# Ternary chunks by GpSimd, a magnitude sum by VectorE and squares two blocks later in a macaron block

### Which function is being tuned?

```python
def ternarize_weights(w):
    gamma = jnp.mean(jnp.abs(w))
    return jnp.sign(jnp.round(w / (gamma + EPS))) * gamma

def bitlinear(x, w):
    xn = layer_norm(x)
    x_hat = xn + jax.lax.stop_gradient(absmax_quant(xn) - xn)
    w_hat = w + jax.lax.stop_gradient(ternarize_weights(w) - w)
    return jnp.einsum('bsd,od->bso', x_hat, w_hat)

def _L0_ffn_ref(x, w_fc, w_proj):        # w_fc 2048 x 512, w_proj 512 x 2048
    h = bitlinear(x, w_fc)
    h = jax.nn.gelu(h, approximate=False)
    return bitlinear(h, w_proj)

# x is 2 x 2048 x 512
x = x + 0.5 * _L0_ffn_ref(_layernorm(x), w_fc, w_proj)
x = x + _L0_attn_ref(_layernorm(x), W, b)
x = x + 0.5 * _L0_ffn_ref(_layernorm(x), w_fc, w_proj)
```

### What was edited?

Chunk 3 of the first quarter of `wf`, chunks 2 and 3 of its second quarter, and chunk 3 of the first quarter of `wp` (each 128 rows by 512 columns) are made ternary by GpSimd, in three instructions each (two comparisons and a subtraction); VectorE makes the rest of these pieces in two. VectorE makes its half of the second `wf` quarter before its magnitude sums, and sums chunk group 3 of `wp`, which ScalarE did in block 0. The threshold of `wp` and its first ternary piece come one block earlier on VectorE, ahead of the low half of block 1. ScalarE does the square of a block of tile 0 two blocks later. The waits and counts follow. (`D` is 512, `DC` is 4.)

```diff
--- before.py
+++ after.py
@@ -164,6 +164,7 @@
         wp_st = [X[:, 2 * SUB:4 * SUB, :], region(2048, 4096).rearrange("p (c d) -> p c d", d=D)]
         WT_st = X[:, 6 * SUB:8 * SUB, :]
+        low_g, high_g = region(7176, 256, F16), region(7432, 256, F16)
         ut = region(4104, 2048, F16).rearrange("p (r h d) -> p r h d", r=4, h=2)
         ut_rows = region(4104, 2048, F16).rearrange("p (r k) -> p r k", r=4)
@@ -239,6 +240,7 @@
         thr_f = sem("thr_f")
         low_ready, sign_ready = sem("mask_ready"), sem("sign_ready")
         tern_f, tern_p = sem("tern_f"), sem("tern_p")
+        tern_g, mask_g = sem("tern_by_gpsimd"), sem("masks_by_gpsimd")
         tsum_ready, tsum_saved = sem("tsum_ready"), sem("tsum_saved")
         u_chain, u_scale, u_hi, u_lo = (sem(n) for n in ("u_chain", "u_scale", "u_hi", "u_lo"))
@@ -492,7 +494,7 @@
             def load_WT(c):
                 if c == 0:
-                    pool.wait_ge(tern_f, 7)
+                    pool.wait_ge(tern_f, 6)
                 pool.dma_start(WT_st[:, c, :], WT_v[:, c, :]).then_inc(s_WT[c // 2], 16)
             def ln_pow_F(k):
@@ -560,9 +562,26 @@
             for i in range(SUB):
                 pool.wait_ge(ln_v["F"], i + 1)
                 nc.gpsimd.tensor_copy(hl0[:, 0, i, 0:D], (vb if i < 2 else ub)[:, i % 2, :]).then_inc(ln_hi["F"], 1)
+
+            def ternary_g(k, j, src, dst):
+
+                if k > 0:
+                    pool.wait_ge(tern_g, k)
+                ts(low_g, src, theta[:, j, 1:2], None, ALU.is_lt).then_inc(mask_g, 1)
+                ts(high_g, src, theta[:, j, 0:1], None, ALU.is_gt).then_inc(mask_g, 1)
+                pool.wait_ge(mask_g, 2 * k + 2)
+                tt(dst, high_g, low_g, ALU.subtract, saturate=False).then_inc(tern_g, 1)
+
+            pool.wait_ge(thr_f, 2)
+            ternary_g(0, 0, wf_st[:, DC - 1, 0:D], wf_quarter(0)[:, 1, 1, :])
+            for c in range(2):
+                ternary_g(1 + c, 0, wf_st[:, 2 + c, D:2 * D], wf_quarter(1)[:, 1, c, :])
             pool.wait_ge(s_wp[3], 16)
             load_x(2)
             load_x(3)
+            pool.wait_ge(thr_p, 3)
+            ternary_g(3, 1, wp_st[0][:, 3, :], wp[:, 3, :])
+            pool.wait_ge(tern_g, 4)
             rows_F(1)
             rows_F(2)
             pool.wait_ge(tern_p, 2)
@@ -583,7 +602,10 @@
                 wait(pe, gelu_done, s - 1)
                 pe.wait_ge(x0_saved, i + 1)
                 for c in range(DC):
-                    pe.wait_ge(tern_f, c + 1 if j == 0 else DC + j)
+                    if j < 2 and c >= (DC - 1, 2)[j]:
+                        pe.wait_ge(tern_g, c - DC + 2 if j == 0 else c)
+                    else:
+                        pe.wait_ge(tern_f, c + 1 if j == 0 else DC - 1 + j)
                     for h in range(2):
                         last = nc.tensor.matmul(H[s % 2][:], xT0[:, DC * h + c, i * P:(i + 1) * P],
                                                 wf_quarter(j)[:, c // 2, c % 2, :],
@@ -638,6 +660,8 @@
                 u = SUB * n + i
                 if n == 0:
                     pe.wait_ge(tern_p, j + 1)
+                    if j == 0:
+                        pe.wait_ge(tern_g, 4)
                 wait_turned_g(pe, Q)
                 first, last_q = (j == 0, j == 3) if n == 0 else (s % 8 in (0, 1), s % 8 in (6, 7))
                 if first and n > 0:
@@ -806,8 +830,8 @@
             def first(b):
                 if b == 4:
-                    pe.wait_ge(abs_act, 5)
-                    pe.wait_ge(abs_dve, 4)
+                    pe.wait_ge(abs_act, 4)
+                    pe.wait_ge(abs_dve, 5)
                     nc.tensor.matmul(A[0][:, 0:4], ones32[:], absum[:, 1, 0:4], start=True, stop=True
                                      ).then_inc(total_ready, 1)
                 if b == 6:
@@ -942,9 +966,12 @@
                 for s in range(STEPS):
                     gelu(0, s)
                     high(0, s)
-                    square(0, s)
+                    if s >= 2:
+                        square(0, s - 2)
                     hooks(s)
                     rows(0, s, False, False, True)
+                square(0, STEPS - 2)
+                square(0, STEPS - 1)
             def hidden(Q, G=None):
@@ -979,7 +1006,7 @@
             def sign(k):
                 if k > 0:
-                    act.wait_ge((tern_f, tern_p)[k - 1], (DC + 3, 3)[k - 1])
+                    act.wait_ge((tern_f, tern_p)[k - 1], (DC + 2, 3)[k - 1])
                 else:
                     act.wait_ge(thr_p, 3)
                 j = min(k, 1)
@@ -1011,8 +1038,6 @@
             act.wait_ge(scal, 5)
             def first(b):
-                if b == 0:
-                    abs_sum_p(3)
                 if b in (6, 8, 10):
                     sign((6, 8, 10).index(b))
@@ -1509,7 +1534,9 @@
                         low16.rearrange("p (h c) d -> p h c d", h=2), tern_f)
             def ternary_p(i):
-                ternary(1, wp_st[i // 2][:, 4 * (i % 2):4 * (i % 2) + 4, :], wp[:, 4 * i:4 * i + 4, :], low16, tern_p)
+                w = 3 if i == 0 else 4
+                ternary(1, wp_st[i // 2][:, 4 * (i % 2):4 * (i % 2) + w, :], wp[:, 4 * i:4 * i + w, :], low16[:, 0:w, :],
+                        tern_p)
             def abs_sum(c, a, w, k):
                 dve.wait_ge(s_wf[c], 16)
@@ -1536,7 +1563,7 @@
             V.tensor_scalar(theta[:, 0, 1:2], gam[:, 0:1], -0.5 * MEAN, -0.5 * EPS_BIT, ALU.mult, ALU.add
                             ).then_inc(thr_f, 1)
             dve.wait_ge(thr_f, 2)
-            for c in range(DC):
+            for c in range(DC - 1):
                 ternary(0, wf_st[:, c, 0:D], wf_quarter(0)[:, c // 2, c % 2, :], low16[:, 0, :], tern_f)
@@ -1550,8 +1577,9 @@
                 V.tensor_reduce(absum[:, 1, c:c + 1], wp_st[1][:, 4 * (c - 2):4 * (c - 2) + 4, :], AX.XY, ALU.add,
                                 apply_absolute_value=True).then_inc(abs_dve, 1)
+            ternary(0, wf_st[:, 0:2, D:2 * D], wf_quarter(1)[:, 0], low16[:, 0:2, :], tern_f)
             abs_sum_p(2)
-            ternary_f(D, D)
+            abs_sum_p(3)
             dve.wait_ge(scal, 5)
             def first(b):
@@ -1561,7 +1589,7 @@
                 if b == 7:
                     ternary_signed(0, wf_st[:, :, 3 * D:4 * D].rearrange("p (h c) d -> p h c d", h=2), wf_quarter(3),
                                    sign16.rearrange("p (h c) d -> p h c d", h=2), tern_f)
-                if b == 1:
+                if b == 0:
                     dve.wait_ge(total_ready, 2)
                     V.tensor_reduce(gam[:, 1:2], A[0][:, 0:4], AX.X, ALU.add).then_inc(scal, 1)
                     dve.wait_ge(scal, 6)
@@ -1571,8 +1599,8 @@
                                     ).then_inc(thr_p, 1)
                     V.scalar_tensor_tensor(cs[:], gam[:, 1:2], MEAN, cs[:], ALU.mult, ALU.mult).then_inc(thr_p, 1)
                     dve.wait_ge(thr_p, 3)
-                if b in (1, 5):
-                    ternary_p((1, 5).index(b))
+                if b in (0, 5):
+                    ternary_p((0, 5).index(b))
                 if b in (9, 11):
                     i = (9, 11).index(b)
                     ternary_signed(i + 1, wp_st[1][:, 4 * i:4 * i + 4, :], wp[:, 4 * (i + 2):4 * (i + 2) + 4, :], sign16, tern_p)
```

### What did one profiled run look like?

One profiled execution on the slowest core, in us unless ns is written; L12 is line 12 of the kernel. 1 busy time (PEld: TensorE's weight loads), 2 busy tenths in 40 slices (PEclk: granted clock), 3 DMA queues, 4 the chain that ended last, 5 costly groups with the idle time before them and its releaser, 6 DMA issues.

```text
span 1046.6 us, 16829 instructions
## 1 busy us (share of the span) xinstructions
PE 1021.1 (98%) x5178; PEld 483.5 (46%) x5178; DVE 791.9 (76%) x1423; ACT 745.5 (71%) x1633; POOL 432.5 (41%) x1118
## 2 busy tenths in 40 slices
PE   3999999999999999999999999999999999999998
PEld 1444544445454455544544544454444444444443
DVE  7989787887868678888688785788766767766645
ACT  6876787786868656687587685565877767766875
POOL 1537556463627336444173133254422334333310
PEclk9999999999999999999999999999999999999999
DMA  9675868588657757666557587576566767755764
GB/s 361 121 135 114 177 121 166 94 157 164 132 111 140 143 98 150 105 113 117 95 110 123 92 159 113 122 164 129 114 137 124 142 130 131 148 104 111 139 128 111
DMA packets 436777, 139.80 MB, mean 134 GB/s; under 512 B 425936, under 2 KB 425936, under 8 KB 436176
## 3 DMA queue, kind: packets, MB, share of 16 engines
q1 hardware_dynamic: 430560, 123.00, 61.0%
q0 software_dynamic: 4576, 15.73, 6.0%
q10 hardware_dynamic: 1552, 0.01, 0.1%
HBM read 25.17 MB, written 8.39 MB: 32 GB/s over the span
## 4 chain that ended last, share of the span: by engine, by line
PE 81%; DVE 6%; DMA 4%; POOL 3%; issue 3%; ACT 1%; SPq 1%; DVEq 0%; POOLq 0%; ACTq 0%
PE A L647 35%; PE H L596 17%; PE HY L596 8%; PE S L691 7%; PE HG L596 4%; PE S L665 3%; PE H L588 2%; DMA Gacc<-WT 2%; DMA X<-wfT 1%; PE SQ L665 1%; PE SQ L762 1%; DVE scratch L1305 1%; DVE scratch L1144 1%; DVE X L1152 1%; ACT xT L976 1%
## 5 line engine op out<-in xcount | busy, mean ns | idle before, releaser
L647 PE MATMUL A<-wp,scratch 128*128 128x512 fp8e4 x1984 | 468.1, 379 | 0.8 <-DVE X L1152 0.5
L647 PEld LDWEIGHTS A<-wp,scratch 128*128 128x128 f16 x1984 | 193.6, 98 | 236.2 <-issue 2.2
L1144 DVE SCALAR_TENSOR_TENSOR scratch<-scratch,kap 128x512 f16<-128x512 f32 x256 | 191.1, 747 | 102.7 <-ACT scratch L896 101.5
L596 PE MATMUL H<-wf,xT 128*128 128x512 fp8e4 x960 | 227.3, 379 | 2.2 <-DMA xT<-scratch 1.0
L896 ACT ACTIVATE scratch<-scratch,kap 128x512 f16<-128x512 f32 x256 | 184.8, 722 | 8.3
L903 ACT ACTIVATE scratch<-scratch 128x512 fp8e4<-128x512 f32 x256 | 157.5, 615 | 0.0
L596 PEld LDWEIGHTS H<-wf,xT 128*128 128x128 f16 x960 | 92.7, 98 | 111.8 <-DVE HG L1132 3.3
L596 PE MATMUL HY<-wf,xT 128*128 128x512 fp8e4 x480 | 123.2, 379 | 0.0
L479 POOL TENSOR_TENSOR g_half<-g_tot 128x8 f32<-128x8 f32 x31 | 9.1, 295 | 271.3 <-ACT scratch L903 271.3
L888 ACT ACTIVATE scratch<-scratch,hscale 128x512 f32<-128x512 f32 x60 | 43.3, 721 | 107.5 <-DVE scratch L1138 107.4
L888 ACT ACTIVATE scratch<-HY,hscale 128x512 f32<-128x512 f32 x60 | 41.0, 683 | 79.2 <-PE HY L596 79.2
(11 more groups left out here) (270 smaller groups left out, 1486.1 us busy)
## 6 DMA issues: line engine op xcount, KB each, us to landing
out<-X SPq DMA_DIRECT2D x32, 256.0 KB, 2.5
X<-x POOLq DMA_DIRECT2D x14, 512.0 KB, 5.0
X<-wfT SPq DMA_DIRECT2D x4, 1024.0 KB, 9.7
scratch<-scratch SPq DMA_TRANSPOSE x256, 3.2
qT<-WT POOLq DMA_DIRECT2D x12, 256.0 KB, 3.9
Gacc<-WT POOLq DMA_DIRECT2D x12, 256.0 KB, 3.9
X<-wpT SPq DMA_DIRECT2D x2, 1024.0 KB, 15.8
scratch<-wpT SPq DMA_DIRECT2D x2, 1024.0 KB, 20.1
```

What stands on the lines that cost most here:

```text
L596: last = nc.tensor.matmul(dst[:], xT_block(G // 2, rows, h, c), wf[:, G % 2, block, c, :], start=start and c == 0 and h == 0, stop=False, ...
L647: last = nc.tensor.matmul(A_of(u)[:], GT[:, Q % T_RING, 4 * h + f, :], wp[:, 4 * j + f, :], start=(first and f == 0 and h == 0), stop=(las ...
L1144: V.scalar_tensor_tensor(g[:, D:2 * D], gf[:, Q % G_RING, :], kap[:, 0:1], g[:, 0:D], ALU.mult, ALU.subtract).then_inc(lo_done, 1)
```

### What were the times without the change?

| what | value |
|---|---|
| time, median of 3 | 1047.08 us (1046.64 to 1048.05) |
| the profiled execution | 1048.39 us, its span 1046.6 us |
| TensorE matmul (PE) busy | 1021.1 us, 98% |
| VectorE (DVE) busy | 791.9 us, 76% |
| ScalarE (ACT) busy | 745.5 us, 71% |
| GpSimd (POOL) busy | 432.5 us, 41% |
| granted TensorE clock | 1.0 in all of the 40 slices |

### Faster or slower?

| kernel | time, median | spread |
|---|---|---|
| before, same series | 1048.37 us (6 runs) | 1046.64 to 1051.39 |
| changed | 1057.38 us (6 runs) | 1056.07 to 1058.14 |

The account below looks back on a forecast made before the run. TensorE was taken as the bound from block 5 of tile 0. At most about 2 us could be gained, mostly eaten by GpSimd's price: sum -1.8 to +2 us, likeliest -0.4, giving 1046.7 us, range 1045.0 to 1049.0.

Parts of the forecast that it names:

- TensorE is the bound from block 5 on, and a shift of the steady run is passed on: From block 5 of tile 0 TensorE has next to no idle time; a shift in its start passes on one to one.
- A chunk costs GpSimd 2 to 2.5 us: Three GpSimd instructions per 128x512 chunk, estimated from a cast taking 0.6 us alone, take 2 to 2.5 us.
- The wp chunk is ready at 34.5 to 36.5 us: GpSimd's chunk for the second product comes at 34.5 to 36.5 us, against 35.7 before.
- The first chunk comes at 22.5 to 24.5 us: GpSimd's first chunk, for block 0, comes at 22.5 to 24.5 us against 23.5 before.
- The magnitude sum is off VectorE's path, and ScalarE without it frees the GELU: VectorE gains a 2.3 us sum off the path; ScalarE's 1.89 us sum had caused block 3's 0.41 us GELU wait.
- Each GpSimd instruction waits for the VectorE one in flight and holds up the next: Beside VectorE ternary work, GpSimd instructions wait and delay VectorE's next; based on a two-column operation that lasted 2.32 us.
- The later squares only clear ScalarE for the GELUs: Moving tile 0's squares later only clears ScalarE for the GELUs; no size of its own was given.
- What a wait costs: Before the second product, waits counted by length: 0.41 us for a GELU in block 3, 0.33 us for weights.

### Why was the prediction wrong?

The forecast was 1046.7 us, no measurable change, within 1045.0 to 1049.0. The changed kernel took 1057.38 us, 9.0 above before.

**The main cause.** Making a chunk ternary takes GpSimd 4.4 us and more, about twice the forecast, and it made four chunks one after another. The last one, for the first `wp` quarter, was ready at 41.35 us, when TensorE had been idle for 5.3 us; the eight matmuls behind that wait then ran at the lower clock and cost 1.6 us more. The second product started at 41.45 us instead of 35.72. With that chunk back on VectorE it started at 37.37 us, so 4.1 of the 5.7 us are this chunk's. In time its price shows with the squares in their own blocks: 1056.30 us with it and 1050.90 without, 5.4 us, the largest difference that one part made. Taken back alone in the changed kernel it gave only 2.1 us. The rest of the 9 us has two further sources: the late squares, and the other three chunks, beside which VectorE is slower.

**TensorE is the bound from block 5 on, and a shift of the steady run is passed on.** Right, as far as the runs can tell. The shift was 7.35 us at 46.5 us and 9.06 us at 107 us, and the spans differ by 9.7. With only the `wp` chunk moved the shift was 2.28 us at the second product and still 2.28 at 100 us; the profiled spans then differ by 0.9 and the medians by 1.4, within what runs of one kernel differ.

**A chunk costs GpSimd 2 to 2.5 us.** This is the step that failed. The forecast took a cast of 128x512, 0.61 us, as the price of each of three instructions, and added a little. The two comparisons against a per-partition threshold took 1.59 and 1.58 us each beside an idle VectorE, and the subtraction 1.15: 4.4 us for a chunk, twice the estimate. What failed is the choice of the operation and not of the neighbour: the casts had a VectorE magnitude sum beside them, and beside such a sum a comparison took 1.57 us, no more than beside an idle VectorE. The Trainium skill, page "GPSIMD Engine Reference", section 4.1 "Engine selection", puts GpSimd at about half of VectorE's speed for two inputs and roughly at line rate for one input; the cast comes near that, at 0.61 us against 0.49 for VectorE's one-input comparison of the same width, and GpSimd's own one-input comparison does not, at 1.59 us.

**The wp chunk is ready at 34.5 to 36.5 us.** Wrong, at 41.35. Apart from the size, the chunks were costed one by one, each from the moment of its input. Put in a row, GpSimd was busy from 18.29 to 35.25 us with three chunks and two DMA issues, although the `wp` threshold was there at 32.56. With only the `wp` chunk moved it was ready at 37.90 and the kernel took 1050.29 us against 1048.86; so even a GpSimd with nothing else to do was 2.3 us late with it. In the changed kernel it was 3.45 us later still, 2.6 of them the queue.

**The first chunk comes at 22.5 to 24.5 us.** Right: 23.15. But the gain of having it early was lost, because VectorE had its own third chunk only at 23.70. Its two-input ternary instruction took 1.05 to 1.52 us there against 0.75 before. The forecast had said that GpSimd's instructions would hold up VectorE's, and had given that no number. With the three `wf` chunks, the sum and the earlier threshold alone the kernel took 1050.90 us, 2.0 above before (ratio 1.0028, 1.0012 to 1.0045). In its profile the `wp` piece came 2.0 us late, 0.8 by a single-column VectorE instruction stretched beside GpSimd and 1.2 by a first product that stayed longer at the lower clock, part of which differs between executions. No run takes the chunks, the sum and the threshold apart.

**The magnitude sum is off VectorE's path, and ScalarE without it frees the GELU.** Right. VectorE was idle for 0.91 us just ahead of the `wp` threshold, and TensorE's wait of 0.41 us for a GELU in block 3 is gone. What this gave was lost elsewhere.

**Each GpSimd instruction waits for the VectorE one in flight and holds up the next.** Half right. The first comparison ran on GpSimd from 18.29 to 20.16 us, and VectorE's two-input instruction ran from 18.74 to 19.80 inside it, 0.31 us longer than alone. In the changed kernel VectorE's instructions of this form took 0.30 to 0.77 us longer beside GpSimd. GpSimd's comparisons took 0.14 to 1.29 us longer than beside an idle VectorE, except the one beside a magnitude sum, which took no longer. The Trainium skill, page "SBUF — State Buffer", section "Who interferes with whom", states that a VectorE instruction with two SBUF inputs contends with a GpSimd one that reads SBUF. The traces agree, with the 1.06 us of that instruction against 0.75 alone. The forecast's waiting to the end is not what this pair shows. Other pairs do end together: the two-column GpSimd operation of 2.31 us ended at 44.87 us and VectorE's ternary instruction at 44.81, and in the kernel with the `wf` chunks, the sum and the threshold alone a one-column VectorE instruction took 0.94 us instead of 0.15 and ended at 33.95, with a GpSimd subtraction that ended at 33.93.

**The later squares only clear ScalarE for the GELUs.** Wrong. The last squares of tile 0 fell behind its last block, GpSimd's scale chain of tile 0 started 1.5 us late, and TensorE's wait in tile 1 grew from 0.56 to 2.27 us. The forecast looked only at the first blocks and not at who waits for the last square. With the late squares as the only change the kernel took 1051.07 us against 1049.39 (ratio 1.0022, 1.0009 to 1.0036), with a wait of 2.28 us; with the squares alone taken back the wait was 0.57 us.

**What a wait costs.** The forecast counted a wait as its length. Behind waits of 5.30, 3.76, 2.55 and 2.28 us the next eight matmuls took 3.53, 3.57, 3.12 and 3.50 us instead of 1.90; behind waits of 2.27 and 2.56 us they took 1.90.

**The sum of the parts.** The medians give 1.4 us for the `wp` chunk alone, 1.7 for the squares alone and 2.0 for all the rest, 5.1 together, of 9.0. Most of the other 3.9 us comes from the `wp` chunk and the `wf` chunks together: the kernel with both and the squares in their blocks took 1056.30 us, 7.4 above before, where the two alone add up to 3.4. The queue and the slow matmuls, of which the kernel with the `wp` chunk alone had neither, belong to this; since each of these medians is uncertain by 1.5 us or more, a finer split is not shown. It also stayed open why the changed kernel gained only 2.1 us when the `wp` chunk alone was taken back and 6.5 when the squares were taken back too. One profile shows 1.7 us of it, slow matmuls in tile 1 behind a wait of 2.55 us that the changed kernel's own profile does not have.

### What carries over to other kernels?

Before work moves to an idle engine, write down its queue in order with a start and an end for each piece, from the durations of the very operation on that engine, and compare the last end with the moment at which it is needed; a price for a piece taken singly hides the queue. Where the consumer is TensorE without slack, ask also what the wait does to its clock. And when an instruction is deferred by some blocks, look at the last one of the tile and at who waits for all of them, not at the first blocks where it makes room.

### What did the runs show of the hardware?

On GpSimd, 128x512 elements took 1.58 to 1.59 us as a comparison with a per-partition scalar and 1.15 us as a float16 subtraction into fp8, beside an idle VectorE, and 0.61 us as a cast from float32 to float16, beside a VectorE magnitude sum. A comparison beside such a sum took 1.57 us, and two such sums took 4.47 us, against 2.29 for one with GpSimd idle; beside VectorE instructions with two inputs a comparison took 1.7 to 2.9 us. A one-input VectorE comparison of 128x2048 took 2.24 us instead of 1.28 beside a GpSimd subtraction of 1.15 us.

TensorE at full clock came back from a wait of 2.28 us and from one of 2.55 us at a granted clock of 0.66 over the next 5 us, and from one of 2.27 us (changed kernel, tile 1) and one of 2.56 us (the `wp` chunk alone, second product) with eight matmuls in 1.89 to 1.90 us. The runs do not settle what tells these apart. At the start, with the first product beginning between 19.7 and 20.1 us in every profile, the step from 0.43 to 0.22 us a matmul came between 26.1 and 28.9 us.
